# Pair-sorted experts: denominators on ScalarE, another order around the visit table, and scatters back that wait for counted visits

## What was changed

- ScalarE adds the small constant to the denominators and copies them out of PSUM; VectorE did so.
- VectorE finishes the keys of the last block before it orders the visits, and writes the table after it divided block 1. TensorE multiplies these keys and values before it makes the table, and the projection of the last queries no longer waits for the table.
- The table's product has 128 columns of constants instead of 3 and makes a fourth row: for each tile the count of visits up to and with it. The order is read out of PSUM in place, without a copy.
- Each scatter back waits for that count, which GpSimd loads from the table into registers, eight at a time.
- Visits that aren't needed go to a 17th tile, whose rows are zero.

```diff
--- before.py
+++ after.py
@@ -65,10 +65,11 @@
         (tile_of * P)[:, None].astype(np.float32),
         ((tile_of + 1) * P)[:, None].astype(np.float32),
         every(np.arange(visits)),
+        (tile_of[:, None] <= np.arange(T)[None, :]).astype(np.float32),
     ]
-    nowhere = [0, (T - 1) * P, (T - 1) * row + D + 1 + E]
+    nowhere = [0, T * P, (T - 1) * row + D + 1 + E]
     table = np.stack([expert_of * wrow, tile_of * P, tile_of * row + D + 1 + expert_of], axis=1) - np.array(nowhere)
-    parts.append(table.astype(np.float32))
+    parts.append(np.concatenate([table, np.ones((D, 1)), np.zeros((D, D - 4))], axis=1).astype(np.float32))
     last = np.zeros((D, 1), dtype=np.float32)
     last[0:3, 0] = nowhere
     parts.append(last)
...
@@ -178,17 +180,16 @@
         overlap = sb("overlap", [P, NP])
         meets = sb("meets", [P, NP])
         visited = sb("visited", [P, 1])
-        order = sb("order", [P, 1])
-        is_visit = sb("is_visit", [P, NI])
-        table = sb("table", [3, NI], I32)
+        picks = sb("picks", [P, NI + T])
+        table = sb("table", [4, NI + T], I32)
 
         xs = sb("xs", [P, T * ROW])
-        xsT = sb("xsT", [P, T * P])
+        xsT = sb("xsT", [P, (T + 1) * P])
         token = sb("token", [P, T], U32)
         h = sb("h", [P, NH, KC, P])
-        acc = sb("acc", [P, T * D])
-
-        at = np.cumsum([0, P, NV, NP, E, T, NP, 1, 1, NI, 3, 1]).tolist()
+        acc = sb("acc", [P, (T + 1) * D])
+
+        at = np.cumsum([0, P, NV, NP, E, T, NP, 1, 1, NI, T, P, 1]).tolist()
         before = cst[:, at[0]:at[1]]
         kv_mask = cst[:, at[1]:at[2]]
         pair_keys = cst[:, at[2]:at[3]]
...
@@ -198,9 +199,10 @@
         tile_from = cst[:, at[6]:at[7]]
         tile_to = cst[:, at[7]:at[8]]
         visit_no = cst[:, at[8]:at[9]]
-        table_cols = cst[:, at[9]:at[10]]
-        nowhere = cst[0:3, at[10]:at[11]]
-        assert at[11] == consts.shape[1]
+        tiles_upto = cst[:, at[9]:at[10]]
+        table_cols = cst[:, at[10]:at[11]]
+        nowhere = cst[0:4, at[11]:at[12]]
+        assert at[12] == consts.shape[1]
 
         banks = ctx.enter_context(nc.psum_tensor("banks", [P, 8, 512], F32))
         xT_ps = [banks[:, i % 2, :] for i in range(len(PARTS))]
...
@@ -208,8 +210,8 @@
         vg_four = [banks[:, i:i + 2, 0:R * (D + E)].rearrange("p b (r n) -> p b r n", r=R) for i in (2, 6, 2, 6)]
         k_ps = [banks[:, i, :].rearrange("p (t d) -> p t d", t=4) for i in (4, 1, 0, 5)]
         rank_ps = banks[:, 5, 0:(T + 1) * NP].rearrange("p (t c) -> p t c", c=NP)
-        order_ps = banks[:, 7, NV:NV + 1]
-        table_ps = banks[0:3, 7, 256 + NV:256 + NV + NI]
+        order_ps = banks[:, 6, NV:NV + 1]
+        table_ps = banks[:, 6, 2 * P + NV:2 * P + NV + NI + T]
         kv_ps = [banks[:, i, :] for i in (6, 7, 6, 6)]
         num_ps = [banks[:, 2:4, :] if k % 2 == 0 else banks[:, 0:2, :] for k in range(NBLK)]
         gatesT_ps = banks[0:4 * E, 5, :]
...
@@ -344,7 +348,12 @@
                 table[row:row + 1, i:min(i + LOADS, NI)], engines=[engine], min_val=0, max_val=top,
                 skip_runtime_bounds_check_because="sums of one-hot picks from a table of offsets")[1]
 
-        W_TOP, T_TOP, G_TOP = (E - 1) * WROW, (T - 1) * P, (T - 1) * ROW + D + 1 + E
+        def visits_upto(s, n):
+
+            return nc.values_load_multi_w_load_instructions(
+                table[3:4, NI + s:NI + s + n], engines=[mybir.EngineType.Pool], min_val=1, max_val=NI)[1]
+
+        W_TOP, T_TOP, G_TOP = (E - 1) * WROW, T * P, (T - 1) * ROW + D + 1 + E
 
         @block.sync
         def _(sp):
...
@@ -398,6 +407,7 @@
         @block.gpsimd
         def _(pool):
             nc.gpsimd.memset(eps[:], LN_EPS).then_inc(eps_set, 1)
+            nc.gpsimd.memset(den_eps[:], DEN_EPS).then_inc(eps_set, 1)
             nc.gpsimd.memset(ones[:], 1.0).then_inc(ones_set, 1)
             nc.gpsimd.memset(ones_bf[:], 1.0).then_inc(ones_set, 1)
             nc.gpsimd.memset(zero_bf[:], 0.0).then_inc(ones_set, 1)
...
@@ -463,17 +473,17 @@
                 nc.gpsimd.tensor_copy(token[:, a:b], xs[:].rearrange("p (s c) -> p s c", c=ROW)[:, a:b, D]
                                       ).then_inc(token_done, 1)
 
-            def give_back(s):
-
-                if s == 0:
-                    pool.wait_ge(token_done, len(XGROUPS))
-                    pool.wait_ge(base_out, 16 * NBLK)
-                pool.wait_ge(acc_done, BOUND[s])
+            def give_back(s, visits):
+
+                pool.wait_ge(token_done, len(XGROUPS))
+                pool.wait_ge(base_out, 16 * NBLK)
+                pool.wait_ge(acc_done, visits)
                 nc.gpsimd.indirect_dma_start(
                     out=out_rows, out_offset=bass.IndirectOffsetOnAxis(ap=token[:, s:s + 1], axis=0),
                     in_=acc[:, s * D:(s + 1) * D], in_offset=None, compute_op=ALU.add).then_inc(out_written, 16)
 
             nc.gpsimd.memset(vext[:, :, D:NV], 1.0).then_inc(vext_set, 1)
+            nc.gpsimd.memset(xsT[:, T * P:(T + 1) * P], 0.0).then_inc(spare_set, 1)
             normalise(2)
             normalise(3)
             normalise(4)
...
@@ -485,14 +495,17 @@
             nc.gpsimd.memset(acc[:], 0.0).then_inc(acc_set, 1)
             for n in range(len(XGROUPS)):
                 token_numbers(n)
+            pool.wait_ge(table_done, 1)
             for s in range(T):
-                give_back(s)
+                if s % LOADS == 0:
+                    counts = visits_upto(s, LOADS)
+                give_back(s, counts[s % LOADS])
 
         @block.scalar
         def _(act):
             nc.scalar.dma_start(ident_t[:], ident_in_dram).then_inc(ident_in, 16)
             nc.scalar.dma_start(wkvg_f[:], wkvg).then_inc(wkvg_in, 16)
-            act.wait_ge(eps_set, 1)
+            act.wait_ge(eps_set, 2)
             nc.scalar.activation(warm[:, 0:1], eps[:], ACT.Sqrt).then_inc(warm_done, 1)
 
             def deviation(i):
...
@@ -535,6 +548,12 @@
                 act.wait_ge(q_done, k + 1)
                 nc.scalar.activation(qf[:, blk_cols(k)], q_ps[k], ACT.Exp).then_inc(qexp_done, 1)
                 nc.scalar.activation(q_relu[:, blk_cols(k)], q_ps[k], ACT.Relu).then_inc(qexp_done, 1)
+
+            def denominators(k):
+                act.wait_ge(num_done, k + 1)
+                nc.scalar.activation(den[:, blk_tiles(k), :].rearrange("p (b r) h -> p b r h", r=2),
+                                     num_ps[k][:, :, 0:2 * NV].rearrange("p b (r n) -> p b r n", r=2)[:, :, :, D:NV],
+                                     ACT.Identity, bias=den_eps[:, 0:1]).then_inc(den_done, 1)
 
             def copy_attT(k):
                 act.wait_ge(attT_done, k + 1)
...
@@ -584,12 +603,16 @@
             exp_q(0)
             exp_gates(1)
             exp_k(2)
+            denominators(0)
             exp_q(1)
             exp_k(3)
+            denominators(1)
             copy_attT(0)
             exp_q(2)
             exp_q(3)
             copy_gatesT()
+            denominators(2)
+            denominators(3)
             for k in range(1, NBLK):
                 copy_attT(k)
             copy_xsT(0)
...
@@ -706,17 +729,18 @@
                                                op0=ALU.is_lt, op1=ALU.mult).then_inc(table_step, 1)
                 dve.wait_ge(table_step, 3)
                 nc.vector.tensor_reduce(visited[:], meets[:], AX_X, ALU.max).then_inc(table_step, 1)
+                dve.wait_ge(table_step, 4)
+                nc.vector.tensor_scalar(picks[:, NI:NI + T], tiles_upto, visited[:], None, ALU.mult
+                                        ).then_inc(counts_picked, 1)
 
             def order_visits():
                 dve.wait_ge(order_done, 1)
-                nc.vector.tensor_copy(order[:], order_ps).then_inc(table_step, 1)
-                dve.wait_ge(table_step, 5)
-                nc.vector.tensor_scalar(is_visit[:], visit_no, order[:], visited[:], ALU.is_equal, ALU.mult
+                nc.vector.tensor_scalar(picks[:, 0:NI], visit_no, order_ps, visited[:], ALU.is_equal, ALU.mult
                                         ).then_inc(table_step, 1)
 
             def keep_table():
                 dve.wait_ge(table_made, 1)
-                nc.vector.tensor_scalar(table[:], table_ps, nowhere, None, ALU.add).then_inc(table_done, 1)
+                nc.vector.tensor_scalar(table[:], table_ps[0:4, :], nowhere, None, ALU.add).then_inc(table_done, 1)
 
             def late_shift():
                 dve.wait_ge(top_done, T)
...
@@ -772,9 +796,6 @@
             def divide(k):
                 ts = blk_tiles(k)
                 four = num_ps[k][:, :, 0:2 * NV].rearrange("p b (r n) -> p b r n", r=2)
-                dve.wait_ge(num_done, k + 1)
-                nc.vector.tensor_scalar(den[:, ts, :].rearrange("p (b r) h -> p b r h", r=2), four[:, :, :, D:NV],
-                                        DEN_EPS, None, ALU.add).then_inc(den_done, 1)
                 dve.wait_ge(den_done, k + 1)
```

(23 more changed lines are left out.)

## The program it belongs to

```python
def _L0_attn_ref(x, Wq, Wk, Wv, Wo):          # 16 heads of width 8
    Qf, Kf = elu(heads(x @ Wq)) + 1, elu(heads(x @ Wk)) + 1
    Kv = einsum('bhlm,bhln->bhmn', Kf, heads(x @ Wv))
    num = einsum('bhlm,bhmn->bhln', Qf, Kv)
    den = einsum('bhlm,bhm->bhl', Qf, sum(Kf, axis=2)) + 1e-6
    return join_heads(num / den[..., None]) @ Wo

def _L0_ffn_ref(x, gate_w, gate_b, w1, b1, w2, b2):   # 8 experts, 2 of them for each token
    probs = softmax(einsum('bsd,ed->bse', x, gate_w) + gate_b)
    topk_vals, topk_idx = top_k(probs, 2)
    h = relu(einsum('bsd,edh->bseh', x, w1) + b1)      # 128 -> 256
    expert_out = einsum('bseh,eho->bseo', h, w2) + b2  # 256 -> 128
    sel = take_along_axis(expert_out, topk_idx[..., None], axis=2)
    return sum(sel * topk_vals[..., None], axis=2)
```

## Where the time went without the edit

| | |
|---|---|
| time, median of 3 (lowest, highest) | 113.08 us (112.85, 113.33) |
| the profiled execution: time, span | 112.77 us, 111.0 us |
| granted TensorE clock, mean over the span | 0.98 |
| busy: PE, DVE, ACT, POOL | 97.1, 55.8, 62.0, 50.8 us |
| 118 expert products of the first layer and of the second, PE busy | 36.5 and 36.1 us |
| 16 scatters back, POOL busy | 25.0 us |

### One profiled run, no edit

How to read it: one execution, slowest core, us unless ns; L and a number is a source line. 1 busy time by engine, 2 the same in 40 slices (tenths; PEclk the granted TensorE clock), 3 DMA queues, 4 the chain that set the end, 5 groups by cost and what they waited for, 6 DMA issues and landing times.

```text
span 111.0 us, 2880 instructions
## 1 busy us (share of the span) xinstructions
PE 97.1 (88%) x770; PEld 89.2 (80%) x770; DVE 55.8 (50%) x222; ACT 62.0 (56%) x175; POOL 50.8 (46%) x61
## 2 busy tenths in 40 slices
PE   6948796999969899989999999999999999999500
PEld 6836685696836788979999999999999999998500
DVE  0799489889996942232434333333434344342400
ACT  4369798635455222038666676777766666666200
POOL 5026500677876778101002305050442558787860
PEclk9999999999999999999999999999999999999975
DMA  2998000011116981696978648657767687443422
GB/s 78 298 265 317 27 6 0 0 51 54 51 54 184 296 246 55 125 262 185 267 219 256 129 119 185 171 156 150 170 176 158 138 207 155 56 45 26 45 25 22
DMA packets 16703, 15.06 MB, mean 136 GB/s; under 512 B 1936, under 2 KB 16272, under 8 KB 16560
## 3 DMA queue, kind: packets, MB, share of 16 engines
q1 hardware_dynamic: 13584, 12.50, 39.0%
q0 software_dynamic: 2816, 2.18, 13.7%
q10 hardware_dynamic: 288, 0.20, 0.6%
HBM read 11.64 MB, written 3.23 MB: 134 GB/s over the span
## 4 chain that ended last, share of the span: by engine, by line
PE 69%; DVE 14%; DMA 4%; ACT 3%; issue 3%; POOLq 2%; POOL 1%; SPq 1%; DVEq 0%
PE banks L1063 25%; PE banks L1074 23%; PE banks L1032 4%; PE banks L1027 4%; DMA x_tok<-in_x 4%; PE banks L981 3%; PE banks L1002 2%; ACT xrow L509 2%; PE banks L914 2%; PE banks L1046 2%; DVE kf L756 2%; POOLq L115 2%; DVE stats L611 1%; POOL out L472 1%; DVE idx L648 1%
## 5 line engine op out<-in xcount | busy, mean ns | idle before, releaser
L557 ACT ACTIVATE h<-banks,w_now 128x128 f32<-128x128 f32 x118 | 36.9, 365 | 17.4 <-PE banks L1063 17.4
L472 POOL DMA_INDIRECT out<-acc,token x16 | 25.0, 1563 | 31.0 <-DVE acc L804 29.2
L804 DVE SCALAR_TENSOR_TENSOR acc<-banks,xs,acc 128x128 f32 x59 | 20.7, 351 | 35.0 <-PE banks L1074 33.8
L1063 PE MATMUL banks<-xsT,w_now 128*128 x236 | 36.5, 278 | 0.4 <-issue 0.4
L1074 PE MATMUL banks<-w_all,h 128*128 x236 | 36.1, 276 | 0.0
L1063 PEld LDWEIGHTS banks<-xsT,w_now 128*128 128x128 f32 x236 | 30.9, 192 | 0.8 <-issue 0.6
L1074 PEld LDWEIGHTS banks<-w_all,h 128*128 128x128 f32 x236 | 30.9, 192 | 0.3
L456 POOL DMA_INDIRECT sorted_dram<-xrow,slot x16 | 16.4, 1028 | 5.4 <-issue 4.3
L981 PEld LDWEIGHTS banks<-vext,kf 128*128 128x128 f32 x32 | 4.1, 190 | 3.0 <-DVE kf L756 3.0
L914 PE MATMUL banks<-wkvg_f,xT 128*128 128x136 f32 x32 | 4.8, 289 | 1.6 <-ACT xT L515 1.5
L541 ACT COPY attT<-banks 128x512 f32<-128x512 f32 x4 | 2.3, 587 | 6.9 <-PE banks L1013 6.9
(11 more groups left out here) (99 smaller groups left out, 107.8 us busy)
## 6 DMA issues: line engine op xcount, KB each, us to landing
w_now<-in_w1b SPq DMA_DIRECT2D x59, 129.0 KB, 2.9
w_all<-in_w SPq DMA_DIRECT2D x1, 1032.0 KB, 7.7
out<-res SPq DMA_DIRECT2D x4, 256.0 KB, 4.3
xs<-sorted_dram SPq DMA_DIRECT2D x3, 276.0 KB, 4.9
x_tok<-in_x SPq DMA_DIRECT2D x3, 256.0 KB, 4.3
xs<-sorted_dram SPq DMA_DIRECT2D x2, 138.0 KB, 2.3
x_tok<-in_x SPq DMA_DIRECT2D x2, 128.0 KB, 2.5
sorted_dram<-xrow,slot POOLq DMA_INDIRECT x16
```

The lines of the kernel that those rows point to most:

```text
L472: nc.gpsimd.indirect_dma_start(out=out_rows, out_offset=bass.IndirectOffsetOnAxis(ap=token[:, s:s + 1], axis=0), in_=acc[:, s * D:(s + 1) ...
L557: nc.scalar.activation(h[:, i % NH, c, :], h_ps[i % NHP][:, c * P:(c + 1) * P], ACT.Relu, bias=w1_now[:, i % NW, H + c:H + c + 1]).then_in ...
L804: nc.vector.scalar_tensor_tensor(out=mine, in0=y_ps[i % NYP], scalar=xs[:, bass.ds(goff, 1)], in1=mine, op0=ALU.mult, op1=ALU.add).then_in ...
L1063: last = nc.tensor.matmul(h_ps[i % NHP][:, c * P:(c + 1) * P], w1_now[:, i % NW, c * P:(c + 1) * P], xsT[:, bass.ds(toff, P)], start=True, ...
```

## Forecast, written ahead of the run

The prediction took the scatters back, waiting for bounds with GpSimd behind, to set the end. From 113.08 us it took 0.1 for the middle stage and 2.1 for the last scatter's start: 110.9 us, range 109.0 to 112.3.

## Measured

Run time went down by 0.82%.

The kernel after takes 112.09 us (median), the kernel before 112.84 us in the same comparison. The ratio is 0.9918, with an interval of 0.9897 to 0.9939: faster by 0.8%, that is 0.9 us by the ratio and 0.75 us by the two medians. The time lies inside the predicted range of 109.0 to 112.3 us, but the gain is well under half of the 2.2 us that were forecast. The profiled execution has a span of 110.2 us (111.0 before), at a mean granted clock of 0.992. The ratios leave out executions that were disturbed and over 1.5% longer than the fastest of their kernel, as does the median of 112.68 us of the last experiment (113.3 with them); the two traces with constant counts are of such executions, so that only intervals inside them are used.

What follows compares the result with a forecast made beforehand.

Steps and rivals of the forecast that it cites:

- the start of the last scatter: End, GpSimd: with counted visits the last scatter starts at 104.2 or 103.2 us, not 106.00; 2.1 us booked.
- The number of real visits: Visits before the end: 16 tiles and 27 borders give up to 59; two or three rings leave 56 or 57.
- The distance from the accumulation to the scatter: End, GpSimd: the last scatter starts about 0.3 us after the last real accumulation.
- The middle stage: Before the visits: third keys about 1 us earlier, some 0.6 us at the last numerator, 0.1 us booked.
- The denominators: Before the visits: ScalarE takes about 0.25 us off VectorE's path; the product of the counts gives about 0.2 back.
- The table is ready 2 us later, far ahead of its first use on TensorE: Middle stage: the table comes 2 us later, well before TensorE first uses it; no cost was booked.
- GpSimd's chain of dispatches untouched: Before the visits: the third group's rows hang on GpSimd's dispatches, which the change leaves as they were.
- the rows of the third group: Before the visits: they land at about 49.6 us, just when TensorE wants them, so only 0.1 us is booked.
- The rival: Visits: scatters and register loads of counts hold up weight transfers, 1 us over the gain, 114.1 us; chance of slower 0.04.

Runs made afterwards that it cites:

- the last experiment: Kernel after with scatters back as in the kernel before (constant bounds, one wait each, no loads of counts), against the kernel before: ratio 1.0019, median 112.68 us.

## Looking back

### Why the prediction was right in direction and more than twice too large

**The main cause.** The kernel is faster because the scatters back wait for the visits that each tile really has, and not for a bound: at the end GpSimd has no backlog, and the last scatter starts at 105.37 us instead of 106.00. With the scatters alone put back to their bounds, with one wait each and no loads of counts, and all else of the change kept, the kernel took 1.0019 times the time before (0.9975 to 1.0063), so the gain of 0.8% is theirs, all of it as far as this interval tells. The prediction named this cause, scatters of 1.56 us that fall behind a bound, and said that GpSimd would idle before the last tile, which it does, 1.04 us. 110.9 us was forecast, 2.2 us under the time before, and 112.09 was measured, with a ratio of 0.9918; the way was right, the size was not.

How large the backlog was, the prediction read too roughly. It said that the last two scatters were behind. In the kernel before, the last but one starts 0.28 us after its 57th accumulation, as one without a backlog does. Only the last is late: the 57th and the 59th accumulation lie 1.15 us apart (103.86 and 105.01) and two scatters 1.86, so it starts at 106.00 instead of 105.29, 0.71 us late. The other part of what the counts can bring is that the last scatter needn't wait for the 59th visit.

**The term that was mis-sized: the start of the last scatter.** It was forecast at 103.2 to 104.2 us, booked as 2.1 us earlier than before, and was 105.37, 0.63 us earlier. Two of its parts were wrong.

- *The number of real visits.* The prediction estimated 56 or 57 of 59, from two or three rings of pairs inside one tile. There are 58, so the one visit less saves 0.57 us. By the accumulations of the kernel before, the 58th ends at 104.44 us; with the old delay of 0.28 the scatter would have started at 104.72, 1.28 us earlier than before (0.71 of backlog and 0.57 of the visit), instead of 1.8 to 2.8. Against the 2.1 us in its sum this is the larger error, 0.8 us. The prediction called the number an estimate and said itself that with 59 real visits only 0.7 us would be left; nothing that it had read fixed the number.
- *The distance from the accumulation to the scatter.* The prediction took 0.3 us from a kernel in which only one wait stood ahead of each scatter. The change also moved two long fulfilled waits (token numbers, stored base) out of their `if`, ahead of every scatter, and then it is 0.79 us. With the counts written as constants and three waits ahead of each scatter the delay was 0.79 and the time 112.05 us; with constants and one wait it was 0.28 and the time 111.57 (the intervals of these two times overlap, the delays in the traces don't). So the two further waits cost 0.51 us at the last scatter, and the register in the wait costs nothing that these runs show. The chain of waits shows how: the wait for the accumulations is an instruction of its own, 16 of them in the kernel after and one in the kernel before, and 0.49 us pass between its end and the scatter. The Trainium skill says on its page Perfetto Trace Analysis, section Identifying Dependency Chains, that an instruction which waits on several engines may get separate semaphore instructions ahead of it with the further conditions; this trace agrees, with 16 such instructions, and puts 0.51 us on it on GpSimd.

**The middle stage.** The prediction had the keys of the last block about 1 us earlier, worth 0.6 us at the last numerator (the product of the last block's queries with keys times values), of which 0.1 us would be kept at the end. Nothing of it was kept that the runs show: with this stage put back to its old order, and all else of the change left, the kernel took 111.60 us, ratio 0.9898 (0.9859 to 0.9938).

- The keys were finished 0.8 us earlier (31.62 instead of 32.40), about 1 us if one takes off that this execution had been 0.25 us behind since the dispatches began; this step came as forecast. But the product of keys and values also waits until the masked product of the block before has left its bank. That mask comes behind the order of the visits on VectorE, so TensorE idled 1.24 us until it and started at 32.35 instead of 32.44. The last numerator was 0.1 us later, not 0.6 earlier; with the 0.25 us taken off, the new order is worth about 0.15 us here. The prediction had overlooked this second wait of the same function.
- The denominators: 0.31 us on ScalarE for 0.22 on VectorE, and 0.23 for the product of the counts. VectorE's work on the visits starts at 28.23 us in both kernels, though the profiled execution after was 0.25 us behind until then; the product of the counts takes it back. As forecast, the two cancel.
- "The table is ready 2 us later, far ahead of its first use on TensorE" was true of TensorE and false of the transfers. With the table the twelve transfers of weights start 2.2 us later (35.02 instead of 32.78) and lie on top of the last dispatches. The prediction called GpSimd's chain of dispatches untouched; its starts were (41.42 instead of 41.32 for the last one), but not its landing. The request for the sorted rows, which waits until all dispatches have landed, came 2.85 us after the start of the last dispatch before and 3.64 us in the kernel after; four further runs with the late table had 3.5 to 4.3, and the one with the stage in its old order 2.3. SyncE, which makes the request, had issued the weights by 41.69 and waited. That transfers of weights and dispatches are in each other's way is the likely reason; packets weren't followed one by one. The prediction was right that the rows of the third group are what TensorE then meets; they landed 0.44 us later instead of at the same time, and 0.14 us of it was left at the 58th accumulation. How much of the 0.44 us is the late table's is open: 0.25 us are this execution's own lag, and counted from the last dispatch the group landed after 8.3 us in the kernel before and 8.7 in the kernel after, while four other runs with the late table had 8.2 to 9.3, and the one with the old order 7.1.

**The sum as measured.** From the two traces: 1.28 us gained by real counts, 0.51 lost by the two more waits, 0.14 lost by the later visits (less than what two executions differ by): the last start moves 0.63 us, from 106.00 to 105.37. From there the span ends after 4.83 us instead of 5.00. Together that is 0.8 us of span (111.0 to 110.2). What made the last 0.17 us was not isolated; in the three traces of other runs that can be used for it this end takes 4.9 to 5.0 us. The DMA page of the Trainium skill (DMA: Bandwidth & Descriptors, section Anatomy of one DMA — SWDGE (gpsimd) path) says that the fixed cost of a DMA is mostly the wait until its last write is confirmed, above all in HBM. The trace bears this out only in part. 3.3 us of the span lie behind the last record of GpSimd (105.37 + 1.55 = 106.92). The packets run from about 107.4 to 108.3, SyncE, which waits until the last scatter has landed, goes on at 108.7, and the last 1.5 us are the end of the program. So 0.4 us lie between the last packets and the landing; that the confirmation is the largest part isn't shown.

**The rival.** The prediction's way to a slower end was that loads of the counts and scatters among the visits hold up the transfers of weights. That isn't seen: from the 16th to the 40th visit the distance between the two kernels stays 0.39 to 0.45 us, so both take the same time per visit. The loads have another price: with the bounds as waits, but the loads and three waits kept, the kernel took 115.94 us, because the second load of eight counts keeps GpSimd idle 2.4 us longer, and a backlog carries that to the end. Without the loads and the two further waits it took 1.0019 times the time before. In the kernel after the load is hidden but for 0.7 us at the ninth scatter, as GpSimd idles there.

### What to carry to other kernels

If the last transfer is issued behind a backlog, replace the bounds it waits for by counts; but first work out the gain: how late the last transfer starts behind what it waits for (here 0.71 us beyond the usual 0.28), and how far the real count lies below the bound (here one visit of 59, 0.57 us). Keep waits that are fulfilled for good out of a loop whose instruction is on the path: move them ahead of its first pass. And when a table or an address comes later, look at all transfers that start from it and at what they will then meet in the queues, not only at the engine that reads it last.

### What the runs showed of the hardware

- GpSimd starts an indirect DMA 0.28 us after the accumulation it waits for when this is its only wait, and 0.79 us after it when two fulfilled waits stand ahead of it (16 separate wait instructions instead of one). Whether one further wait would do the same was not tried. In a backlog the two forms are equal: 1.86 us from start to start.
- A load of eight register values from SBUF, with a check of their bounds for each (16 further instructions), held GpSimd's instructions for 3.7 us, 1.85 of them the load itself. Part of it ran beside the scatter ahead, so that two scatters in a backlog lay 4.26 us apart instead of 1.86: 2.4 us more.
- The indirect DMAs that dispatch the rows landed later when bulk transfers were issued closer ahead of the last of them: with twelve loads of 129 KB issued from 32.8 us on, the request that waits for the last of them came 2.3 and 2.9 us after its start, with the same loads issued from 34.7 to 35.8 us on 3.5 to 4.3 us.
